# Table stage and product stage of a graph kernel in one block, with a ring of prepared scatter groups and tile-major matrices

**Profile.** One profiled execution on the slowest core, in us unless ns is written; L12 is line 12 of the kernel. 1 busy time (PEld: TensorE's weight loads), 2 busy tenths in 40 slices (PEclk: granted clock), 3 DMA queues, 4 the chain that ended last, 5 costly groups with the idle time before them and its releaser, 6 DMA issues. The chain is left out here.

```text
span 2613.2 us, 39974 instructions
## 1 busy us (share of the span) xinstructions
PE 1194.5 (46%) x12261; PEld 590.1 (23%) x12261; DVE 1858.3 (71%) x3958; ACT 794.9 (30%) x1929; POOL 1288.5 (49%) x1016
## 2 busy tenths in 40 slices
PE   1111111111111111111111109999999979889888
PEld 1111111111111111111111103344344422333334
DVE  9988788888888888888888610013221479999996
ACT  0000000113321333121111130000001379999995
POOL 2788888888888888888888820000000210000001
PEclk6555555555555555555555559999999979999996
DMA  7767677589898989876666689998988743233331
GB/s 233 242 191 231 191 227 196 131 204 219 203 220 206 217 209 215 208 165 141 131 141 132 131 249 424 392 382 333 424 363 325 252 136 89 86 86 88 88 86 44
DMA packets 491620, 537.89 MB, mean 206 GB/s; under 512 B 132032, under 2 KB 447997, under 8 KB 473373
## 3 DMA queue, kind: packets, MB, share of 16 engines
q1 hardware_dynamic: 127165, 285.60, 29.6%
q10 hardware_dynamic: 249904, 245.78, 29.2%
q0 software_dynamic: 114480, 5.67, 11.1%
HBM read 368.64 MB, written 168.31 MB: 205 GB/s over the span
## 5 line engine op out<-in xcount | busy, mean ns | idle before, releaser
L643 POOL DMA_INDIRECT table<-amount,cell x782 | 1220.0, 1560 | 294.0 <-issue 280.6
L464 DVE SCALAR_TENSOR_TENSOR equal<-key_row,keys,masks 128x1280 bf16<-128x1280 f32 (+9 forms) x790 | 692.2, 945 | 0.2 <-DVE parts L450 0.2
L596 PE MATMUL totals<-parts_g,equal 128*128 128x6 bf16 x4345 | 128.7, 167 | 1022.0 <-DVE is_tile L473 1021.9
L314 ACT ACTIVATE held<-held 128x128 f32<-128x128 f32 x600 | 179.1, 301 | 786.5 <-issue 776.3
L596 PEld LDWEIGHTS totals<-parts_g,equal 128*128 128x128 bf16 x4345 | 122.0, 104 | 1033.5 <-DVE is_tile L473 1033.3
L1072 PE MATMUL banks<-ring,xs 128*64 128x512 f32 x1200 | 291.2, 601 | 92.9 <-DMA ring<-counts_dram 91.6
L1102 POOL DMA_DIRECT2D parts_dram<-xs x7 | 5.5, 780 | 531.2 <-DVE xs L914 530.8
L1315 POOL COPY v_tile<-acc 128x64 f32 x175 | 41.5, 238 | 442.4 <-PE banks_d L1354 441.8
L456 DVE SCALAR_TENSOR_TENSOR equal_tail<-key_row,keys,masks 128x1280 bf16<-128x1280 f32 x156 | 235.2, 1546 | 19.4 <-issue 16.7
L1339 PE MATMUL banks_d<-held 96*128 (+2 forms) x700 | 193.0, 366 | 41.7 <-ACT att L1216 32.2
L1218 ACT ACTIVATE att<-att,shift 128x1024 f32<-128x1024 f32 (+1 forms) x175 | 208.1, 1189 | 0.0
(11 more groups left out here) (225 smaller groups left out, 1794.6 us busy)
## 6 DMA issues: line engine op xcount, KB each, us to landing
table<-acc ACTq DMA_DIRECT2D x100, 800.0 KB
held<-table ACTq DMA_DIRECT2D x24, 3200.0 KB
ring<-counts_dram SPq DMA_DIRECT2D x60, 1280.0 KB, 11.7
ring<-weights_dram SPq DMA_DIRECT2D x60, 1280.0 KB, 10.5
key_row<-keys_dram SPq DMA_DIRECT2D x79, 640.0 KB
weights_dram<-held ACTq DMA_DIRECT2D x24, 1600.0 KB
counts_dram<-c_tile ACTq DMA_DIRECT2D x24, 1600.0 KB
count<-counts_dram SPq DMA_DIRECT2D x150, 256.0 KB, 2.9
```

Source lines behind the costliest of these rows:

```text
L314: ins = nc.scalar.activation(w_tile[:, b, s], cells[:, s, :, 0], ACT.Copy, accum_out=deg_parts[:, s, bass.ds(t, 1)])
L464: ins = nc.vector.scalar_tensor_tensor(equal[b][:, OWN_AT[j]:OWN_AT[j + 1]], key_row[:, b, j * P:GE], keys[:, bass.ds(g * G + j, 1)], own_ ...
L596: nc.tensor.matmul(sums, equal[b][:, at:at + P], parts_g[:, b, j, :], start=False, stop=True, skip_group_check=True)
L643: nc.gpsimd.indirect_dma_start(out=table, out_offset=bass.IndirectOffsetOnAxis(ap=cell[:, b, j:j + 1], axis=0), in_=amount[:, b, j, :], in ...
```

**Old kernel.**

- median of 3 runs: 2615.95 us (2614.7 to 2618.33)
- the profiled execution's own time: 2614.88 us
- its span in the profile: 2613.2 us
- VectorE, GpSimd, TensorE, ScalarE busy in the span: 71%, 49%, 46%, 30%
- DMA: 537.89 MB, mean 206 GB/s

**Computes.**

```python
h = relu(layernorm(x)); x = x + lgconv3(h, edge_index)               # deg_inv_sqrt[row]*deg_inv_sqrt[col], 3 rounds, mean of 4
h = relu(layernorm(x)); x = x + sage(h, edge_weight, W_self, W_neigh) # segment_sum(feat[src]*w, dst) / deg
h = relu(layernorm(x)); x = x + cheb_gru(h, w)                        # K=3: two propagations with -dis[src]*w*dis[dst]
h = relu(layernorm(x)); x = x + attention(h, src, dst)                # clip, exp, segment sums over rows
```

**Patch.** Both stages become one block, `tables_and_products`, whose SBUF tiles are carved out of four large areas. GpSimd takes the prepared cells from a ring of 12 slots in place of two buffers, so that VectorE waits for a slot to come free (`slots_free`) and not for the group before the last. When VectorE has prepared all groups it does the first layer norm and scales the features. Product 0 reads each column block from HBM as soon as its four tiles are stored; the counts of tile 23 and tile 24 are copied by VectorE from the tile read back to where TensorE reads them, with no way through HBM. In product 0 five blocks (0, 1, 2, 3, 5) are streamed and block 4 is loaded to stay; block 1 is loaded to stay in product 1. The PSUM sums of product 0 are copied out by VectorE. The table and both matrices are laid out tile by tile: a store of a tile writes one run of 12,800 bytes per partition (before: runs of 512 bytes), the read of a table tile is one run of 25,600 bytes (before: 25 of 1024), and a piece of a streamed block is four runs of 2560 bytes per partition (before: one of 10,240). The keys take two more operations of VectorE at the start.

```diff
+FIRST_STREAMED = (0, 1, 2, 3, 5)
+KEPT_OUT = T - 2
+SLOTS = 12
+ROUNDS = (NG - 1) // SLOTS
...
+def by_tile(dram):
+    return dram.rearrange("(t p f) -> t p f", t=T, p=P)
+
+def piece_of(dram, n, q, tiles=4):
+    t = tiles_of(n).start
+    rows = dram[t * TILE_CELLS:(t + tiles) * TILE_CELLS].rearrange("(j p s c) -> p j s c", j=tiles, p=P, s=T)
+    return rows[:, :, q * PIECE:(q + 1) * PIECE]
...
+            sp.wait_ge(scratch_read, 1)
+            for prop in range(NPROP):
+                dram = counts_dram if prop < SAGE else weights_dram
+                for n in range(NC):
+                    use = streamed_before(prop, n)
+                    if prop == 0 and n < NC - 2:
+                        tiles_stored(tiles_of(n).stop - 1)
+                    if prop == 0 and n == NC - 2:
+                        tiles_stored(KEPT_OUT - 1)
+                    if n in streams(prop):
...
+                            sp.dma_start(ring[:, q, 0:tiles], piece_of(dram, n, q, tiles)).then_inc(piece_landed[q], 16)
+                    elif n in KEPT and prop in loads_of(n):
+                        r = KEPT.index(n)
+                        if prop == 1:
+                            sp.wait_ge(w_split, T + 1)
+                            sp.wait_ge(counts_kept, 3)
+                            sp.wait_ge(deg_summed, 1)
+                            sp.wait_ge(w_stored, 16 * (T + 1))
+                            sp.wait_ge(tail_stored, 16)
...
         @block.scalar
...
+            store(KEPT_OUT - 1, 0, at_need=False)
...
             act.wait_ge(groups_landed, NG)
             for f, half in enumerate(halves):
...
+                act.dma_start(cells[:, half].rearrange("p s c two -> p (s c two)"),
+                              whole[T - 1, :, half.start * 2 * P:half.stop * 2 * P]).then_inc(half_landed[f], 16)
+            act.dma_start(by_tile(counts_dram)[KEPT_OUT].rearrange("p (q f) -> p q f", q=PIECES),
+                          ring[:, :, 3].rearrange("p q s c -> p q (s c)")).then_inc(kept_out_stored, 16)
...
         @block.vector
...
+            def choose_cells(g, b, slot, final=False):
+                dve.wait_ge(slots_free, g + 1)
...
-                dve.wait_ge(groups_landed, g - 2)
-                choose_cells(g - 1, 1 - b)
+                choose_cells(g - 1, 1 - b, slot)
...
-            with dve.Fori(1, NG // 2) as i:
-                next_group(2 * i + 1, 1, i)
-                next_group(2 * i + 2, 0, i + 1)
+            with dve.Fori(0, ROUNDS) as o:
+                with dve.Fori(1, SLOTS // 2) as i:
+                    next_pair(SLOTS // 2 * o + i, (2 * i - 1, 2 * i))
+                next_pair(SLOTS // 2 * (o + 1), (SLOTS - 1, 0))
...
+            def keep_counts(n):
+                if n == NC - 2:
+                    dve.wait_ge(cells_landed, 16 * KEPT_OUT + 16)
+                    nc.vector.tensor_copy(ring[:, :, 3].rearrange("p q s c -> p q (s c)"),
+                                          cells[:, :, :, 1].rearrange("p (q s) c -> p q (s c)", q=PIECES)
+                                          ).then_inc(counts_kept, 1)
+                    return
+                dve.wait_ge(c_stored[0], 16 * PAIRS + 16)
+                for f, half in enumerate(halves):
+                    dve.wait_ge(half_landed[f], 16)
+                    nc.vector.tensor_copy(last[:, half], cells[:, half, :, 1]).then_inc(counts_kept, 1)
...
+            with pool.Fori(0, ROUNDS) as o:
+                for slot in range(SLOTS):
+                    group(SLOTS * o + 1 + slot, slot)
+            for g in range(SLOTS * ROUNDS + 1, NG - 1):
+                group(g, (g - 1) % SLOTS)
```

More of the change, by code:

```diff
@@ L12 @@
+import math
 from contextlib import ExitStack
@@ L185, in build_matrices @@
[L185 to L188, removed]
+    take = carver(ring_area)
+    src_i, dst_i, high_i = take(raw, I32), take(raw, I32), take(raw, I32)
+    w_raw, keys_raw, low_raw, high_raw = [take(raw, F32) for _ in range(4)]
+    keys, dst_row, dst_tile, w_e = [take([P, ECP], F32) for _ in range(4)]
@@ new lines, in tables_and_products @@
+    parts = take([P, ECP, 6], BF16)
+    parts_g = take([P, 2, G, 6], BF16)
+    low_i = take(raw, I32)
+    take = carver(kept_area)
+    equal = [take([P, OWN_AT[G]], BF16) for b in range(2)]
+    key_row = take([P, 2, GE], F32)
+    take = carver(scaled_area)
+    equal_tail, is_row = take([P, 2, TAIL, GE], BF16), take([P, 2, G, P], BF16)
+    cells = k["held"][:, 0:2 * NR].rearrange("p (s c two) -> p s c two", c=P, two=2)
+    w_tile = k["held"][:, 2 * NR:3 * NR].rearrange("p (s c) -> p s c", c=P)
@@ new lines, in tables_and_products @@
+    centred_all = key_row[:].rearrange("p b r -> p (b r)")[:, 0:T * D].rearrange("p (t f) -> p t f", f=D)
+    piece = [4, PIECE, P]
+    ring = ring_area[:].rearrange("p (q j s c) -> p q j s c", q=PIECES, s=PIECE, c=P)
+    held = k["held"][:].rearrange("p (q j s c) -> p q j s c", q=PIECES, s=PIECE, c=P)
+    kept = kept_area[:].rearrange("p (q j s c) -> p q j s c", q=4, s=PIECE, c=P)
+    spare = c_tile[:, 1].rearrange("p s c -> p (s c)")[:, 0:math.prod(piece)]
+    resident = [[held[:, q] for q in range(PIECES)],
+                [kept[:, q] for q in range(4)] + [spare.rearrange("p (j s c) -> p j s c", s=PIECE, c=P)]]
@@ new lines, in tables_and_products @@
+    h_t = c_tile[0:D + 1, 1].rearrange("p s c -> p (s c)")[:, math.prod(piece):math.prod(piece) + BANK]
+    last = c_tile[:, 0]
+    row_parts = xs[:, 0].rearrange("p t f -> p (t f)")[:, 0:3 * BANK].bitcast(BF16).rearrange(
+        "p (b n c) -> p b n c", b=2, n=3)
+    clipped, scale = sb("deg_clipped", [P, 2, T], F32, c), sb("scale", [P, 7, T], F32, c)
+    DINV, DIS, NDIS, INV, ROOT, TWICE, CHEB = range(7)
+    banks = c.enter_context(nc.psum_tensor("banks", [P, 8, BANK], F32))
+    masks = banks[:, 0:3].rearrange("p a c -> p (a c)")
@@ L213, in build_matrices @@
     cells_landed, w_split, c_split = sem("cells_landed"), sem("w_split"), sem("c_split")
-    var_ready, std_ready = sem("var_ready_a"), sem("std_ready_a")
-    stored = [sem(f"tiles_stored{b}") for b in range(2)]
+    var_ready_a, std_ready_a = sem("var_ready_a"), sem("std_ready_a")
+    w_stored, c_stored = sem("w_stored"), [sem(f"c_stored{b}") for b in range(2)]
     FILLED = CHUNK_TILES - 1
     LAST_ROWS = WHOLE_TILES - FILLED * P
+    halves = (slice(0, PAIRS), slice(PAIRS, T))
+    assert {n for n in FIRST_STREAMED} | {KEPT[1], NC - 1} == set(range(NC)) and 4 * (NC - 1) == T - 1
@@ new lines, in tables_and_products @@
+    gate_ready, gate_done = sem("gate_ready"), sem("gate_done")
+    piece_landed = [sem(f"piece_landed{q}") for q in range(PIECES)]
+    piece_used = [sem(f"piece_used{q}") for q in range(PIECES - 1)]
+    kept_landed = [[sem(f"kept_landed{r}_{q}") for q in range(PIECES)] for r in range(len(KEPT))]
+    last_landed = sem("last_landed")
+    h_ready, h_turned, h_copied = sem("h_ready_c"), sem("h_turned_c"), sem("h_copied_c")
+    projected, values_made, values_copied = sem("projected"), sem("values_made"), sem("values_copied")
@@ new lines, in tables_and_products, with streams, loads_of, streamed_before @@
+    parts_step, parts_ready = sem("parts_step"), sem("parts_ready")
+    def streams(prop):
+        return FIRST_STREAMED if prop == 0 else STREAMED
+    def loads_of(n):
+        return (1, SAGE) if n == KEPT[0] else (0, SAGE)
+    def streamed_before(prop, n):
+        earlier = len(FIRST_STREAMED) + (prop - 1) * len(STREAMED) if prop else 0
+        return earlier + sum(m < n for m in streams(prop))
+    def before_streamed(prop, n):
+        place = streams(prop).index(n)
+        if place:
+            return NC * prop + streams(prop)[place - 1]
+        return NC * (prop - 1) + streams(prop - 1)[-1]
@@ L273, in _, with tiles_stored @@
             next_row(NG - 1, 0)
+            def tiles_stored(last_tile):
+                for t in (last_tile - 1, last_tile):
+                    sp.wait_ge(c_stored[t % 2], 16 * (t // 2 + 2))
+            sp.wait_ge(scratch_read, 1)
[8 more added lines that the diff above has]
+                    if n in streams(prop):
+                        if prop == 1 and n == 0:
+                            sp.wait_ge(kept_out_stored, 16)
+                        tiles = 3 if prop == 0 and n == NC - 2 else 4
+                        for q in range(PIECES):
+                            if use and q < PIECES - 1:
+                                sp.wait_ge(piece_used[q], use)
+                            elif use:
+                                sp.wait_ge(sums_ready, before_streamed(prop, n) + 1)
+                            sp.dma_start(ring[:, q, 0:tiles], piece_of(dram, n, q, tiles)).then_inc(piece_landed[q], 16)
[7 more added lines that the diff above has]
+                            sp.wait_ge(tail_stored, 16)
+                        elif prop:
+                            sp.wait_ge(sums_ready, NC * (prop - 1) + n + 1)
+                        else:
+                            sp.wait_ge(xs_ready, NC)
```

(125 more changed lines are left out.)

751 lines of the change are left out of this document (318 added, 433 removed).

**Predicted.** The prediction took GpSimd to bound the kernel until its last scatter, with product 0 behind it bound by reads. It summed 2616 - 115 + 15 + 12 + 3 = 2531 us, with a range of 2500 to 2570 us.

**After the run.** Run time went down by 1.8%.

The changed kernel takes 2569.14 us (median of 4 runs, 2562.42 to 2571.14) against 2615.32 us before in the same comparison: a ratio of 0.9818, with a 95% interval of 0.9806 to 0.9829. It is 46 us faster, where 85 us were forecast. The gain is 1.8%: clear of the noise, but under the 2% from which a change is called faster here, so by that measure the outcome is "the same". The profiled execution took 2562.42 us, 6.7 us less than the median; its span is 2560.7 us.

The account below looks back on a forecast made before the run.

Parts of the forecast that it names:

- the forecast one: Behind the last scatter: product 0's blocks 0 to 4 move under the scatters, saving about 115 us of 149.5 us.
- The chances: Whole kernel: 0.91 for faster, 0.02 for the same, 0.07 for slower.
- A VectorE that runs ahead doesn't shorten the scatters: Scatter stage, 48 to 1518.6 us: GpSimd-bound, so scatters don't shorten; VectorE ends some 185 us sooner, freeing time for product 0.
- The start has two more VectorE operations, and reads beside the last scatters may hold up a few landings: +3 us: Start and last scatters: extra VectorE operations and delayed landings give back 3 us.
- The stated way to the other side: Scatters slower by 0.2 us on each of 782, from GpSimd's longer loop or product 0's reads: about 2690 us; slower, 0.07.
- What stays behind the last scatter, some 35 us: After the last scatter: last tile's read, its VectorE copy, part of block 5 and the narrow block, some 35 us.
- Product 1 reads five wide blocks and not four, and starts while the last tiles are being stored: +15 us: Product 1, 78.3 us before: one more wide block read and a start during the last stores give back 15 us.
- Runs of 2560 bytes cost the reads some efficiency, +12 us: Reads of products near the DMA limit: runs of 2560 bytes in place of 10,240 give back 12 us.
- the two terms: Product 1's extra block and early start, +15 us, and the reads' shorter runs, +12 us.

**Why the direction was right and the gain half of the forecast.**

The forecast was 2531 us, 85 us less than before; 46 us less were measured, and 52.5 us between the two profiled executions, to which the stage times here belong. The main cause of the gain is the forecast one: product 0 runs under the scatters (the small indirect writes of GpSimd into the table, ten a group). It ended 149.5 us behind the last scatter before and ends 24.4 us behind it now; with its reads held back until the scatters were over, it ended 80.8 us later than in the changed kernel. The main cause of the shortfall: the scatters, which set the end of the stage, end 37.3 us later, because two things that were to lie off the path hold up their landings, a VectorE that runs ahead with its loads of key rows (12.2 us more of waits) and the reads of product 0 (14.8 us).

The range of 2500 to 2570 us held by 0.9 us, and one of the four executions (2571.14 us) lies outside it. That is luck in part: without the 10 us by which product 0's end came out better than forecast, the time would have lain above it. The chances were off: 0.91 stood on faster, and 0.02 on a change of less than 2%, which is what came.

- *"A VectorE that runs ahead doesn't shorten the scatters"*: right, but the prediction put its cost at nothing, and it isn't free. With the ring of prepared groups as the only change, the kernel before went from 2614.45 to 2633.2 us, and the last scatter from 1518.6 to 1537.5 us. Before, VectorE waited for GpSimd, and that kept its loads of key rows (640 KB) in one place, 15.8 to 17.6 us into a group of 18.6 us; running free, they fall anywhere in a group, beside the landings for which GpSimd stands still at the next one too. In the changed kernel the gaps (what the scatters stand idle beyond the 0.3 us that each has) from scatter 31 to 689 grew by 12.2 us. Loading the rows only behind the landings that GpSimd waits for, with the run-ahead kept, took the gaps between scatter 31 and 279 from 9.7 us to zero. That shows the place of the rows, with VectorE's work that follows them, as the cause there; from 280 to 689 the cause is not shown.
- *"The start has two more VectorE operations, and reads beside the last scatters may hold up a few landings: +3 us"*: this is the term that was mis-sized most. The scatter stage grew by 37.3 us: 1.6 us at the start, 14.8 us of gaps in the 90 scatters from 690 on, where product 0 is read (the DMA share from 1340 to 1540 us is 0.82, and 0.52 without those reads), 7.6 us at the last group, 1.1 us in small differences, and the 12.2 us of the run-ahead, for which there was no term. Holding the reads back took all of the 14.8 us away. The stated way to the other side named one of the right mechanisms, landings delayed by product 0's reads, at a size (156 us) that didn't come.
- *"What stays behind the last scatter, some 35 us"*: 24.4 us, so this term was 10 us better than forecast.
- *"Product 1 reads five wide blocks and not four, and starts while the last tiles are being stored: +15 us"*: the mechanism was right, the size +28.4 us. The DMA engines are busy for all of its 107 us (a share of 1.00, 0.90 before, when TensorE was busy for 78.1 of 79 us), and a block that waits for its read comes every 16.5 us. With block 5 taken first, from the ring in which it still lay, it fell from 106.7 to 87.2 us and the kernel to 2545.9 us.
- *"Runs of 2560 bytes cost the reads some efficiency, +12 us"*: the mechanism was right. Product 3, bound by its reads, went from 91.6 to 98.4 us, a block from 15.4 to 16.5 us; with runs of 10,240 bytes for the weights it is 91.9 us. The other products that had slack beside their reads lost 0.9 us or less; part of product 1's 28.4 us is of this kind. Together the two terms were forecast at 27 us and measured at 36.7 us.

The Trainium skill, DMA: Bandwidth & Descriptors, Queues, rings and completion order, says that each DMA engine takes turns between the queues it has work for, a packet at a time. That fits what is seen here, small scatters that land later beside other queues' transfers (14.8 us of gaps beside the reads of product 0, none with them held back); the trace shows the waits, not the turns.

What stays open: how much of the 7.6 us at the last group comes from the read of tile 23 and the stores of tile 22, which are now issued together just ahead of it. With product 0's reads held back 4.3 us of it remained; the stores alone weren't taken away. Open, too, is the cause of the gaps from scatter 280 to 689: the traces point to the place of the table reads in a group, but no run moved these alone.

**What to carry to other kernels.**

An engine that waits for a slower one may also be keeping its transfers out of that engine's way: when it is let run ahead, hold its loads to a place behind the waits of the engine that sets the pace. A fixed place alone isn't enough: rows held to the last 2 us of each group left the gaps as large as before. Work moved under a stage bound by small transfers isn't free even where its engines are idle; price it by what its reads add to the waits of those transfers, and read the stage's end, not its busy share. Look at what a ring still holds when a pass ends: taking that block first shortened the next pass by 19 us here.

**What the runs showed that wasn't expected.**

- Slower stores move the reads behind them. With the same bytes, the gaps from scatter 280 to 689 were 2.9 to 5.6 us with stores in runs of 12,800 bytes and free key rows, 10.2 us with the weights in runs of 2560 bytes, and 48.8 us with both matrices in runs of 512 bytes. But the kernel before stores in runs of 512 bytes as well, and its gaps there are zero, and 6.6 us when VectorE runs ahead. What goes with the gaps is when the table tile is read: between 570 and 1130 us, on average 1.6 us into a group in the kernel before (1.7 us with VectorE running ahead), 4.8 us in the changed kernel, 8.9 us with both matrices in runs of 512 bytes.
- A block of 6.55 MB took 16.5 us in runs of 2560 bytes and 15.4 us in runs of 10,240 bytes: 397 against 424 GB/s.
- Moving the row loads from a free place to the last 2 us ahead of a group left the total of the gaps where it was (14.1 and 15.5 us from scatter 31 to 689) and moved them from the first scatter of a group to the third.
